# Attention scores of a fused transformer kernel: fp32 matmuls on four 32-row tiles in place of three-part bf16 stacks

**Profiler page.** How to read it: one execution, slowest core, us unless ns; L and a number is a source line. 1 busy time by engine, 2 the same in 40 slices (tenths; PEclk the granted TensorE clock), 3 DMA queues, 4 the chain that set the end, 5 groups by cost and what they waited for, 6 DMA issues and landing times.

```text
span 280.1 us, 3962 instructions; the slowest of 8 cores (274.3 to 280.1 us)
## 1 busy us (share of the span) xinstructions
PE 224.5 (80%) x1379; PEld 96.7 (35%) x1379; DVE 191.0 (68%) x390; ACT 150.5 (54%) x279; POOL 69.6 (25%) x254
## 2 busy tenths in 40 slices
PE   0188809998989799999834899888879863899994
PEld 0052202333333355553411222323232333465653
DVE  2537806566667004764799999979989999952645
ACT  0145716778787710607543898789989930024014
POOL 7601212221123003030035554334535200010130
PEclk9999975899999899999995555999988996699999
DMA  3465992000000000002576000000000000000000
GB/s 84 49 156 164 176 168 85 0 5 0 2 0 0 2 0 0 2 0 82 145 151 112 0 1 0 1 2 0 2 0 0 2 1 1 2 0 0 2 0 19
DMA packets 8862, 9.94 MB, mean 35 GB/s; under 512 B 859, under 2 KB 8459, under 8 KB 8843
## 3 DMA queue, kind: packets, MB, share of 16 engines
q1 hardware_dynamic: 8843, 9.69, 16.2%
HBM read 6.82 MB, written 2.23 MB: 32 GB/s over the span
## 4 chain that ended last, share of the span: by engine, by line
PE 53%; ACT 14%; DVE 13%; DMA 7%; issue 5%; POOL 5%; SPq 1%; DVEq 0%; ACTq 0%
PE pv L637 9%; PE stb L618 9%; PE sbank L601 9%; PE sbank L552 6%; DMA kst<-k_at 5%; ACT junk L871 5%; PE misc L559 3%; PE misc L626 3%; ACT pT L801 3%; PE stb L685 2%; DVE W L980 2%; PE stb L776 2%; DMA w_first<-in_first 1%; DVE xn_A L935 1%; PE sbank L765 1%
## 5 line engine op out<-in xcount | busy, mean ns | idle before, releaser
L953 DVE TENSOR_REDUCE negm<-sbank 128x2 f32<-128x1024 f32 x64 | 77.7, 1220 | 27.5 <-PE sbank L601 27.4
L801 ACT ACTIVATE pT<-stb 128x512 f32<-128x512 f32 x108 | 62.2, 595 | 21.9 <-PE stb L618 20.1
L601 PE MATMUL sbank<-kst,qst 96*128 96x512 bf16 x128 | 46.3, 452 | 13.0 <-DMA kst<-k_at 6.5
L618 PE MATMUL stb<-qst,kst 99*128 99x512 bf16 x108 | 46.4, 446 | 3.5 <-ACT pT L801 3.1
L637 PE MATMUL pv<-pT,vp 128*32 128x256 f32 x512 | 40.9, 415 | 1.8 <-ACT pT L805 1.8
L552 PE MATMUL sbank<-warm 128*128 128x512 bf16 x127 | 31.7, 402 | 0.0
L871 ACT ACTIVATE junk<-E,cand 128x512 bf16<-128x512 f32 x31 | 22.3, 719 | 9.9 <-POOL cand L476 7.5
L980 DVE MATCH_REPLACE8 W<-top,W 128x512 f32<-128x512 f32 x36 | 24.2, 677 | 0.0
L982 DVE MAX8 top<-W 128x8 f32<-128x512 f32 x36 | 23.6, 685 | 0.3
L601 PEld LDWEIGHTS sbank<-kst,qst 96*128 96x128 bf16 x128 | 11.3, 107 | 32.4 <-issue 11.6
L504 POOL CAST msp<-negm 128x4 bf16<-128x4 f32 x32 | 6.2, 193 | 64.7 <-DVE negm L953 64.5
(11 more groups left out here) (221 smaller groups left out, 302.3 us busy)
## 6 DMA issues: line engine op xcount, KB each, us to landing
qst<-q_at SPq DMA_DIRECT2D x6, 288.0 KB
kst<-k_at SPq DMA_DIRECT2D x6, 288.0 KB
k_at<-split SPq DMA_DIRECT2D x10, 128.0 KB, 2.3
w_B<-in_B SPq DMA_DIRECT2D x1, 896.0 KB, 14.7
q_at<-split SPq DMA_DIRECT2D x6, 128.0 KB, 2.3
row_pack<-in_rows SPq DMA_DIRECT2D x1, 704.0 KB, 7.6
w_A<-in_A SPq DMA_DIRECT2D x1, 576.0 KB, 12.6
qst<-warm SPq DMA_DIRECT2D x3, 96.0 KB
```

What stands on the lines that cost most here:

```text
L601: last = pe.matmul(sbank[n % 2][:, c, :], qst[0:MROW, h, (i + c) * P:(i + c + 1) * P], kst[0:MROW, h, :], start=True, stop=True)
L618: pe.matmul(st_bank(n), kst[0:ROWS, h, kt * P:(kt + 1) * P], qst[0:ROWS, h, :], start=True, stop=True).then_inc(sem("st_done"), 1)
L801: act.activation(pT[g % 2][:, j, c, :], stb[n % 2][:, :], ACT.Exp, scale=SCALE).then_inc(sem("exp_done"), 1)
L953: dve.tensor_reduce(negm[:, h, i:i + 2], sbank[n % 2][:, :, :], AX.X, ALU.max, negate=True).then_inc(sem("max_done"), 1)
```

**Starting point.**

- time, median of 3 runs: 281.68 us (281.63 to 281.94)
- span of the profiled execution (slowest core): 280.1 us
- cores: 274.3 to 280.1 us
- TensorE matmul busy: 224.5 us (80%), 1379 instructions
- VectorE busy: 191.0 us (68%)
- ScalarE busy: 150.5 us (54%)
- GpSimd busy: 69.6 us (25%)
- DMA read from / written to HBM: 6.82 / 2.23 MB

**Reference program.**

```python
def attention_a(x):                      # B has dense weights in place of circulants
    Q, K, V = circulant(x, wq_c, wq_b), circulant(x, wk_c, wk_b), circulant(x, wv_c, wv_b)
    # reshaped to (batch, 512 tokens, 16 heads, 8)
    logits = einsum('bqhd,bkhd->bhqk', Q, K) * 8 ** -0.5
    weights = softmax(logits, axis=-1)
    return circulant(einsum('bhqk,bkhd->bqhd', weights, V).reshape(4, 512, 128), wo_c, wo_b)

def attention_b(src):                    # S = 512, R = 64, top 102 of 512 keys kept
    dense = multi_head(src) @ out_proj_w.T + out_proj_b
    aw = softmax((src @ Qp_w.T + Qp_b) @ (src @ Kp_w.T + Kp_b).T / 8)
    sparse = renormalised(top_k(aw, 102)) @ (src @ Vp_w.T + Vp_b)
    x = layernorm(src + sig * dense + (1 - sig) * sparse)
    return layernorm(x + relu(x @ ff1_w.T + ff1_b) @ ff2_w.T + ff2_b)

x = x + attention_a(norm(x))
x = x + routed_ffn(norm(x))              # the upper half of the tokens, by a router score
x = x + attention_b(norm(x))
x = x + routed_ffn(norm(x))
```

**Modification.** The three-part stacks, the picking matmuls, the trips through DRAM and the splitting of the maxima go. The host permutes the columns of the q and k weights so that each group of 32 partitions (a 32-row tile of TensorE) holds one head of each of the four groups of four heads. Queries are kept as four fp32 copies `qm`, one for each head group, zero outside that group's 8 rows of each tile; keys as two fp32 copies `kx` in which one row that the mask frees (row 24, or row 0 for the last group) is 1. A matmul then contracts over one 32-row tile in fp32; the score pair of a step uses two of the row tiles, and the transposed pair of the same step the other two. Work goes in 8 units of 256 queries by 4 heads, of 4 steps each; a step is one pair of 128x512 score tiles, and, 6 steps later, one pair of 128x512 transposed tiles, each by two matmuls of 256 columns. The maxima go padded into `mpad`, are transposed by TensorE in fp32 and added to the unit's queries by VectorE (`qp`). The transposed tiles rotate over three banks, and pT, oT and the context go by 256 queries. Memsets of vp move from GpSimd to VectorE, 14 warming matmuls are put at the start, the sparse pieces of B are dealt over 38 steps from step 0 in place of standing partly ahead of the steps, and the sparse turns and outputs use the banks of `wide`.

```diff
--- before
+++ after
-PARTS = 3
-SLOT = PARTS * DH
-BLOCK = 32
-MROW = PARTS * BLOCK
-ROWS = MROW + PARTS
...
+HALVES = SEQ // HALF
+UNITS = HALVES * G
+PAIRS = UNITS * OWN * HG // 2
+PER_UNIT = PAIRS // UNITS
+KT_PAIRS = T // 2
+ITEMS = 2 * PAIRS
+ST_BANKS = 3
+LAG = 6
+PV_STEPS = (10, 11)
+TURN_STEP = 4
+CONTEXT_UNITS = 3
+TURNS = UNITS + CONTEXT_UNITS
...
+ONES_AT = (24, 24, 24, 0)
+K_OF = (0, 0, 0, 1)
...
-        split = sb("split", [P, 2, PARTS, SEQ], BF16)
-        qst = sb("qst", [P, H, SEQ], BF16)
-        kst = sb("kst", [P, H, SEQ], BF16)
+        qm = [sb(f"qm{g}", [P, SEQ]) for g in range(G)]
+        kx = [sb(f"kx{n}", [P, SEQ]) for n in range(2)]
+        qp = [sb(f"qp{n}", [P, HALF]) for n in range(2)]
+        mpad = [sb(f"mpad{g}", [P, OWN, P]) for g in range(G)]
         warm = sb("warm", [P, SEQ], BF16)
-        ones = sb("ones", [PARTS, SEQ], BF16)
...
+        low = ps("low", [P, ST_BANKS, SEQ])
+        stb = [low[:, n, :] for n in range(2)]
+        misc = low[:, 2, :]
...
+        max_bank, ctx_bank = pv[:, 0:HALF], pv[:, HALF:SEQ]
...
-            def store_parts(r):
...
             def s_pair(r, n):
-                h, i = divmod(2 * n, T)
-                if i == 0 and r == 0 and h < HG:
-                    pe.wait_ge(sem("picked"), 2 * (h + 1))
-                elif i == 0 and h in (0, HG):
-                    pe.wait_ge(sem(f"stack_in{h // HG}"), STACK_DMAS * DMA * (r + 1 if h else r))
+                u, p = divmod(n, PER_UNIT)
+                at, g = unit_of(u)
+                i, first = p // 2, p % 2 * 2
+                if p == 0 and u < G:
+                    pe.wait_ge(sem("k_in"), 2 * r + K_OF[g] + 1)
+                    if g < 2:
+                        pe.wait_ge(sem("q_low"), 2 * r + g + 1)
+                    else:
+                        pe.wait_ge(sem("q_high"), 2 * r + g - 1)
                 if n > 1 or r:
-                    pe.wait_ge(sem("max_done"), STEPS // 2 * r + n - 1)
+                    pe.wait_ge(sem("max_done"), PAIRS * r + n - 1)
+                tokens = slice(at + i * P, at + (i + 1) * P)
                 for c in range(2):
-                    last = pe.matmul(sbank[n % 2][:, c, :], qst[0:MROW, h, (i + c) * P:(i + c + 1) * P], kst[0:MROW, h, :],
+                    lines = slice((first + c) * VW, (first + c + 1) * VW)
+                    last = pe.matmul(sbank[n % 2][:, c, :], qm[g][lines, tokens], kx[K_OF[g]][lines, :],
                                      start=True, stop=True)
                 last.then_inc(sem("s_done"), 1)
-            def st_item(r, n):
...
+            def st_pair(r, n):
+                u, p = divmod(n, PER_UNIT)
+                g = u % G
+                a, first = p // 2, (1 - p % 2) * 2
+                if p == 0:
+                    pe.wait_ge(sem("q_max"), UNITS * r + u + 1)
+                if n == 0:
+                    pe.wait_ge(sem("q_high"), 2 * (r + 1))
+                    pe.wait_ge(sem("k_in"), 2 * (r + 1))
+                    if r:
+                        pe.wait_ge(sem("sp_exp"), T)
+                for c in range(2):
+                    item = 2 * n + c
+                    if item == 2:
+                        take("misc", ("exp_done", ITEMS * (r + 1)))
+                    elif item >= ST_BANKS:
+                        pe.wait_ge(sem("exp_done"), ITEMS * r + item - ST_BANKS + 1)
+                    lines = slice((first + c) * VW, (first + c + 1) * VW)
+                    for kt in (2 * a, 2 * a + 1):
+                        last = pe.matmul(low[:, item % ST_BANKS, kt % 2 * HALF:(kt % 2 + 1) * HALF],
+                                         kx[K_OF[g]][lines, kt * P:(kt + 1) * P], qp[u % 2][lines, :],
+                                         start=True, stop=True)
+                    last.then_inc(sem("st_done"), 1)
+            def turns(r, v):
+                freed = []
+                if v < UNITS:
+                    pe.wait_ge(sem("max_done"), PAIRS * r + PER_UNIT * (v + 1))
+                    freed.append(("q_max", UNITS * r + v + 1))
+                if v >= CONTEXT_UNITS:
+                    pe.wait_ge(sem("oT_done"), UNITS * r + v - CONTEXT_UNITS + 1)
+                    freed.append(("ctx_done", UNITS * r + v - CONTEXT_UNITS + 1))
+                take("pv", *freed)
+                for i in range(OWN):
+                    if v < UNITS:
+                        last = pe.transpose(max_bank[:, i * P:(i + 1) * P], mpad[v % G][:, i, :], ident[:, :])
+                for i in range(OWN):
+                    if v >= CONTEXT_UNITS:
+                        last = pe.transpose(ctx_bank[:, i * P:(i + 1) * P],
+                                            oT[(v - CONTEXT_UNITS) % 2][:, i * P:(i + 1) * P], ident[:, :])
+                last.then_inc(sem("turned"), 1)
+            def values(r, u, a):
+                g = u % G
+                if a == 0:
+                    take("pv", ("oT_done", UNITS * r + u + 1))
+                if a == 0 and u == 0:
+                    pe.wait_ge(sem("v_ready"), r + 1)
+                pe.wait_ge(sem("exp_done"), ITEMS * r + 2 * (PER_UNIT * u + 2 * (a + 1)))
+                for c in (2 * a, 2 * a + 1):
+                    for j in range(HG):
+                        last = pe.matmul(pv[VW * j:VW * (j + 1), 0:HALF], vp[:, c, HG * g + j, :],
+                                         pT[u % 2][:, j, c, :], start=(c == 0), stop=(c == T - 1))
+                last.then_inc(sem("pv_done"), 1)
             def core(r, step):
-                if step < STEPS and step % 2 == 0:
...
+                if step < PAIRS:
+                    s_pair(r, step)
+                if 0 <= step - LAG < PAIRS:
+                    st_pair(r, step - LAG)
+                if step in TURN_AT:
+                    turns(r, TURN_AT[step])
+                if step in VALUES_AT:
+                    values(r, *VALUES_AT[step])
             def piece(name, k):
...
             def exp_item(r, n):
-                h, c = divmod(n, T)
...
+                u, m = divmod(n, 2 * PER_UNIT)
+                p, c = divmod(m, 2)
+                a, j = p // 2, (1 - p % 2) * 2 + c
+                if u > 1 and m % PER_UNIT == 0:
+                    act.wait_ge(sem("pv_done"), 2 * (UNITS * r + u - 2) + a + 1)
+                act.wait_ge(sem("st_done"), ITEMS * r + n + 1)
+                act.activation(pT[u % 2][:, j, 2 * a:2 * a + 2, :],
+                               low[:, n % ST_BANKS, :].rearrange("p (k q) -> p k q", q=HALF), ACT.Exp, scale=SCALE
+                               ).then_inc(sem("exp_done"), 1)
...
+                    act.wait_ge(sem("qk_proj"), 2 * r + 2)
+                    for n in range(2):
+                        act.activation(kx[n][:, :], stb[1], ACT.Identity, bias=col_k[k][:, n:n + 1],
+                                       scale=mask_k[:, n:n + 1]).then_inc(sem("k_in"), 1)
+                    act.wait_ge(sem("q_low"), 2 * (r + 1))
+                    for g in (2, 3):
+                        act.activation(qm[g][:, :], stb[0], ACT.Identity, bias=col_q[k][:, g:g + 1],
+                                       scale=mask_q[:, g:g + 1]).then_inc(sem("q_high"), 1)
...
+            def turned_in(r, v):
+                dve.wait_ge(sem("turned"), TURNS * r + v + 1)
+                if v < UNITS:
+                    at, g = unit_of(v)
+                    if v > 1:
+                        dve.wait_ge(sem("st_done"), ITEMS * r + 2 * PER_UNIT * (v - 1))
+                    dve.tensor_tensor(qp[v % 2][:, :], max_bank, qm[g][:, at:at + HALF], ALU.add
+                                      ).then_inc(sem("q_max"), 1)
+                if v >= CONTEXT_UNITS:
+                    context(r, v - CONTEXT_UNITS)
...
-            def rest_of_parts(r):
...
+            def low_queries(k):
+                r = ROUND[k]
+                dve.wait_ge(sem("w_first"), DMA)
+                dve.wait_ge(sem("qk_proj"), 2 * r + 1)
+                for g in (0, 1):
+                    dve.tensor_scalar(qm[g][:, :], stb[0], mask_q[:, g:g + 1], col_q[k][:, g:g + 1], ALU.mult, ALU.add
+                                      ).then_inc(sem("q_low"), 1)
...
+    line = np.arange(D).reshape(G, HG, DH).transpose(1, 0, 2).reshape(-1)
+    group = m % VW // DH
+    ones = np.ones(D, np.float32)
+    def by_line(weight):
+        return np.concatenate([weight[:, :D][:, line], weight[:, D:2 * D][:, line], weight[:, 2 * D:]], 1)
+    def on_group(values):
+        return np.where(group[:, None] == np.arange(G), values[:, None], np.float32(0))
+    def on_k(values, one):
+        kept = np.stack([np.where(group < G - 1, values, np.float32(0)), np.where(group == G - 1, values, np.float32(0))], 1)
+        kept[m % VW == ONES_AT[0], 0] = one
+        kept[m % VW == ONES_AT[G - 1], 1] = one
+        return kept
```

More of the change, by code:

```diff
@@ L261, in bc, with sparse_sides @@
             return row.unsqueeze(1).broadcast_to([P, T, D])
[L263 to L270, removed]
+        def sparse_sides():
```

(90 more changed lines are left out.)

396 lines of the change are left out of this document (98 added, 298 removed).

**Effect.** Run time went down by 0.82%.

The changed kernel takes 279.62 us (median of 6 runs, 277.41 to 280.25) against 281.52 us (281.29 to 281.94) for the kernel before on the same chip; the ratio is 0.9918 with a 95% interval of 0.9895 to 0.9941. It is faster, by 0.8%; the 271 us of the forecast would have been 3.7%. In some runs the cores of one half of the chip show a lower granted clock and take some per cent longer; the ratios leave such runs out. The profiled execution has a span of 277.0 us, 3.1 us less than the 280.1 us of before.

A forecast was written before the change was run, and what follows sets the result against it. The prediction took attention A as bound by TensorE (40.6 of 44 us) and B by VectorE (95.9 of 107 us). From 281.7 us it took 4 in A, 5 in B and about 2 for the drain: 271 us, range 256 to 291.

The forecast's parts named there:

- In B five microseconds of VectorE's idle time go: Attention B: steps start at once without waiting for stacks, so 5 us of VectorE's 11 us idle time go.
- About 2 us more for the shorter drain: End of the attention: a shorter drain saves about 2 us beyond the gains of 4 us in A and 5 in B.
- TensorE, some 85 us, stays below it.: Attention B: TensorE's work, some 85 us, stays below VectorE's, which hardly moves from 95.9 us.
- A step takes about 1.3 us; a unit 9 us, eight units 72 us.: Attention A: four row tiles overlap like the values' column tiles; 4 x 1.3 + 2.7 values + 1 turns = 9 us a unit.
- its alternative: Attention A: row tiles overlap only within a pair; step 1.9 us, unit 11.5, kernel near 300 us; chance of slower 0.24.
- the 6 us set for them: Attention A: filling and draining bring the eight units from 72 to 78 us.
- the forecast's number: Attention A: eight units with filling and draining take 78 us.
- Attention A would run from about 20: Attention A: it runs from about 20 to 97 us instead of ending at 101.
- the forecast's 4 us (up to 12 with full overlap): Attention A: it ends at 97 us instead of 101, a gain of 4 us, up to 12 if the overlap is full.
- The tail is untouched.: Tail behind attention B: the change leaves it as it was, with no gain or loss counted.

**Why the prediction was wrong.**

It forecast 271 us, 10.7 us less than before; the kernel won 2.3 us by the ratio ((1 - 0.9918) x 281.5). Faster was right; the size was not.

**Main cause of the measured outcome.** The changed kernel reaches attention B 14.1 us sooner (its projection starts at 112.6 in place of 126.7 us) and then needs 133.7 us for B in place of 122.7. The fp32 form itself makes B longer, whatever the dealing of the top-k. This is shown by pairs of kernels with like work on VectorE. They differ mainly in the form; the kernel before also has nine top-k pieces ahead of its first step and deals the bit search over more of the steps. Lengths in us on the slowest core; the drain is what follows the last score maximum up to the turned context, the tail what follows that up to the next norm:

| form and top-k | up to the last maximum | drain | tail | B |
|---|---|---|---|---|
| bf16, late dealing (the kernel before) | 90.1 | 19.1 | 13.5 | 122.7 |
| fp32, dealt as late | 94.1 | 26.0 | 15.3 | 135.4 |
| bf16, dealt as early as in the changed kernel | 96.0 | 16.6 | 13.1 | 125.8 |
| fp32, early dealing (the changed kernel) | 102.1 | 23.4 | 8.1 | 133.7 |
| bf16, 9 of 13 top-k rounds left out | 89.4 | 15.4 | 12.2 | 116.9 |
| fp32, 9 of 13 top-k rounds left out | 90.9 | 25.2 | 8.1 | 124.1 |

The fp32 form is 12.7, 7.9 and 7.2 us longer, and the greater part of that is the drain, by 6.9, 6.8 and 9.8 us. There TensorE is busy for 20.1 of 23.4 us at a granted clock of 0.73, where before it was busy for 12.1 of 19.1 us at 0.91, and VectorE, which was busy for 18.7 of 19.1 us of the old drain, mostly with top-k, works for 10.8 us and waits for the rest:

```profile
214.70:238.10 23.40, 20.09 (x142) 12.55 (x142) 10.84 (x33) 8.11 (x17) 0.00 (x0) 0.73 0.00 1
216.80:235.90 19.10, 12.14 (x128) 5.51 (x127) 18.66 (x44) 9.03 (x13) 1.64 (x8) 0.91 0.01 2
```

(The first row is of the changed kernel, the second of the kernel before: TensorE's matmuls, its weight loads, VectorE, ScalarE, GpSimd, clock, DMA.) Some 3 of the 11 us are the clock: with warming matmuls in the gaps ahead of and in the drain it stayed at 1.00, the drain took 20.4 us, and the time fell by 1.1%, to 0.9809 of before. The dealing decides where the time is lost rather than how much: dealt late, the top-k leaves B up to the last maximum 8 us shorter, and the drain and the tail take 9.8 us more.

**"In B five microseconds of VectorE's idle time go": the step that failed.** It was argued that steps would start at once and nothing would wait for stacks. VectorE's work in B was forecast well (110.9 against 109.5 us), but its idle time went up, from 13.1 to 22.7 us, and the growth is in the drain (12.6 in place of 0.4 us). A sum of busy time over all of B cannot see on which side of the last maximum work stands, nor who works there.

**"About 2 us more for the shorter drain": the other term that failed.** The drain of B grew, from 19.1 to 23.4 us, and so did that of A, with no top-k beside it: from the last maximum to ctxT 18.3 us in place of 16.5.

**"TensorE, some 85 us, stays below it."** TensorE was busy for 107.6 of 133.7 us in B. Over the whole of B that is still below VectorE's 110.9; in the drain it is nearly twice VectorE's (20.1 against 10.8). The mean granted clock in B was 0.82, as in the kernel before (0.83). The half-clock start of B, which the change was to remove, only came sooner: 0.50 from 132 to 152 us, where it had been 0.50 from 148 to 172. The Trainium skill, "TensorE: Matmul & The Clock Gate", Part 1, says that the granted clock has two levels, 1.2 and 2.4 GHz. The durations here agree, 2.01 and 1.07 us for the same transposed pair.

**"A step takes about 1.3 us; a unit 9 us, eight units 72 us."** The mechanism was right (all four row tiles overlap) and its alternative (they overlap only within a pair, 1.9 us a step) was not: a step took 1.08 us, values 2.0 and turns 0.7 us a unit, a unit 7.69 us. The term was sized too long because the overlap was read from the values matmuls that end A before (64 records in 5.35 us, 0.67 us for 8), and the granted clock of that stretch was 0.68:

```profile
95.75:101.10 5.35, 5.35 (x65) 2.75 (x66) 0.00 (x0) 0.86 (x1) 0.00 (x0) 0.68 0.00 0
```

At full clock 8 such records take 0.50 us (16 took 1.00), and the same working gives 1.0 us for a step. Filling and draining took more than the 6 us set for them: the first transposed pair started 10.8 us behind the first scores. From the end of the q and k projection (10.6 us) to ctxT (88.9 us) A took 78 us, the forecast's number, by errors that cancel.

**"Attention A would run from about 20": the start was missed.** It gave nothing for the start, where the changed kernel finished the q and k projection at 10.6 in place of 18.6 us. With no warming matmuls at the start and GpSimd's memset and mask back behind the first norm, the changed kernel took 9.2 us more. By the slowest core A's ctxT then came at 98.5 in place of 88.9 us (103.9 in the kernel before), on five of the eight cores at 94.5. So of the gain of 15 us at that place 6 to 10 us come from these two side changes, and 5 to 9 us from the fp32 form without stacks, DRAM and picks; the forecast's 4 us (up to 12 with full overlap) were for the latter.

**"The tail is untouched."** It shrank from 13.5 to 8.1 us. It takes both the new form and an early end of the top-k: in the fp32 form it was 8.1 us with 9 of 13 rounds left out, but 10.8 and 15.3 us with the top-k dealt later; in the bf16 form it was 13.1 us with the top-k dealt earlier and 12.2 us with the rounds left out. That the four banks of `wide`, in which the last two sparse tiles are now turned at once, bring the new form's part is argued from the diff; no run took them away.

**What stays open.** Why the fp32 drain is longer even at full clock is not shown: it was 20.4 and 19.4 us there, with warming matmuls on the chain, and no run shortened the 6 steps between a score pair and its transposed pair or took the warming off that chain. With 34 us taken off VectorE, B was still 124.1 us in the fp32 form and 116.9 in the bf16 form; between 166 and 186 us the chain of the fp32 one goes over the tests of the bit search on ScalarE and GpSimd, and no run shortened that search. The half clock early in B was lifted in one run only, for part of its length and together with late dealing (B 132.2 us), so its price is open too.

**What to carry to other kernels.**

Where one engine's work is laid beside another's, compare the two in the stretch behind the last result that both wait for, and not over the whole stage: over B TensorE stayed below VectorE (107.6 and 110.9 us), in the drain it was busy for nearly twice as long as VectorE (20.1 and 10.8 us). Moving VectorE's pieces from one side of that result to the other changed B by 1.7 us in the fp32 form and by 3.1 us in the bf16 form; the form itself made it 7 to 13 us longer. A duration that goes into a forecast is read together with the granted clock of its own stretch: 0.67 us at 0.68 was 0.50 us at full clock. Filling the waits of TensorE with matmuls on a free bank was worth 1.1% here, but nothing was won while waits of 1.4 and 1.6 us were left. A large change brings side changes: put them back one by one, as 6 to 10 of the 14 us won ahead of B came from a warm start and a memset moved (put back together here, so their shares stay open).

**What the runs showed of the hardware.**

- Four fp32 matmuls on four 32-row tiles took 1.08 us at a granted clock of 1.00, where one product over 128 rows takes 0.9 us alone; each product had its own PSUM bank but for the two halves of a transposed tile.
- The four tensor_scalar of the first norm took 5.02 us while GpSimd's memset and affine_select of 128x2048 bf16 and a tensor_tensor ran beside them (1.80, 1.92 and 1.26 us), and 1.12 us without them. The Trainium skill, "SBUF — State Buffer", section "Who interferes with whom", says that VectorE's tensor_scalar can enter a mode with two ports and then contends with GpSimd. The trace agrees in that the four are 3.9 us longer beside GpSimd's work; which mode they ran in it does not show.
- The granted clock did not come back at once with work: TensorE was busy for 4.00 of 4 us at 0.50 in each slice from 140 to 152 us of the changed kernel, and rose only then.

```profile
140.00:144.00 4.00, 4.00 (x20) 2.75 (x24) 3.93 (x8) 3.61 (x8) 1.46 (x7) 0.50 0.01 2
```

- The view's granted clock reads 1.00 in the first microseconds of kernels without warming at the start, where the q and k projection took 3.80 us in place of 2.00: there the durations, not that column, tell the speed. With the changed kernel's warming left out, two cores of one run differed in this: on the slowest the first score pairs took 2.08 us and the column read 1.00 up to 40 us; on another they took 1.13 us, and the column fell to 0.50 at 24 to 28 us.
